# An add of two halves on GpSimd, replaced by an accumulating transfer within SBUF

## Chip, cores and metric

The kernel runs on one core of a Trainium2 chip. The metric is the device time of one execution in microseconds (us). Three runs of the kernel before gave 1817.96, 1818.72 and 1819.20 us; the median is 1818.72 us.

## What is computed

32 embedding tables are looked up for 1024 samples. A compressed interaction network with two layers runs on the result, its two outputs are summed over the embedding dimension, and three dense layers follow. The part that matters here is the second interaction layer: for each sample b and each embedding column d, all 32 fields are multiplied with the 128 outputs of layer one and contracted with a filter.

```python
e = stack([tbl_f[ids[:, f]] for f in range(32)], axis=1)      # 1024 x 32 fields x 32 dims
for W in (filter_0, filter_1):
    z = einsum('bhd,bmd->bhmd', x0, prev)                     # x0 = e
    cur = relu(einsum('bpd,pn->bnd', z.reshape(b, h * m, d), W[0]))
    prev = cur
    outs.append(cur)
z = sum(concatenate(outs, axis=1), axis=-1)                   # 1024 x 256
h = relu(concatenate([z, dense_ctx], 1) @ W_top1 + b_top1)
y = relu(h @ W_top2 + b_top2) @ W_top3
```

## The kernel before

The batch is cut into 8 blocks of 128 samples. A **slot** is one block and one embedding column d: 8 x 32 = 256 slots (SLOTS). A **tile** t is four slots (D_TILE), for which layer one is done at once: 64 tiles. The slots run in one order on all engines, each of which has its own instruction list; semaphores alone tie the lists together, and each engine works its list strictly in order.

For one slot g, TensorE (PE) multiplies the layer-one output p with the layer-two filter in 8 PSUM banks of 4 fields each, three matmuls a bank (lines 497 to 499). Of the 32 fields' partial results, each still to be scaled by that field's embedding value:

- banks 0 to 3 (16 fields) go to ScalarE (ACT). `scale_bank` (line 294) writes 16 scaled pieces of 128 x 128 into `scaled[:, g % 3]`, one semaphore step of `a_taken` a bank. There are three such buffers, and before ACT begins the first bank of slot g it waits for `folded` of slot g - 3 (line 292).
- GpSimd (POOL) folds the 16 pieces to 2 in three adds (`fold_products`): 16 to 8 (line 219), 8 to 4 (line 222), 4 to 2 into `fold[:, g % 3]` (line 227, which steps `folded`).
- banks 4 to 7 (16 fields) go to VectorE (DVE), in 16 multiply-adds (line 428). The first two of them (q = 0 and 1) start from the two folded pieces and wait for `folded` of their slot; the last sum is merged (line 434), passed through relu and added to the block's sum (line 447).

TensorE and ACT work two slots ahead of DVE (A_LEAD = 2): TensorE's list interleaves bank c for ACT of slot g + 2 with bank c for DVE of slot g. Each of the two sides has a ring of three PSUM banks.

Once a tile, DVE computes the products for layer one of a later tile (`z1_chunk`, line 389, five of them), and SP issues eight transfers: two that store the transposed embeddings of a tile to HBM (line 195) and six that read them back repeated over the partitions (`x_rep`, line 164, 256 KB each).

GpSimd's list, beside the folds: 32 gathers for block 0 ahead of the loop, then after each slot's fold two gathers of one field of block 1 (slots 0 to 15), or one gather for a later block (from slot 16 to slot 207), each an indirect transfer that GpSimd issues itself (line 212). After every 32nd slot two small adds (`fold_sum1`, lines 233 and 236) finish layer one's sum of a block. After the loop, TensorE and ACT do the dense layers; they need the last slot's sums.

Of the kernel before, what the change touches and what calls it, by code (L numbers as in the profile page):

```python
# [9 lines left out]
ALU = mybir.AluOpType  # L10
# [18 lines left out]
A_BANKS = 4  # L29
# [21 lines left out]
def build_dlrm(nc, ctx_t, ids, tables, w_top1, b_top1, w_top2, b_top2, w_top3, filt0, filt0_t, mask0, filt1, ident, out):  # L51
    es = ExitStack()
    with es:
        def sb(name, shape, dt):
            return es.enter_context(nc.sbuf_tensor(name, shape, dt))

        def sem(name):
            return es.enter_context(nc.semaphore(name))
# [19 lines left out]
        scaled = sb("scaled", [P, 3, A_UNITS, N2], F32)  # L78
# [55 lines left out]
        ya_ready = sem("ya_ready")  # L134
        yd_ready = sem("yd_ready")
        a_taken = sem("a_taken")
        halved = sem("halved")
        folded = sem("folded")
        mac = sem("mac")
# [69 lines left out]
        @block.gpsimd  # L209
        def _(pool):  # L210
            def gather(k, f):
                nc.gpsimd.indirect_dma_start(  # L212
                    emb[:, k % 3, f, :], None, tables[f],
                    bass.IndirectOffsetOnAxis(ids_sb[:, k, f:f + 1].bitcast(U32), 0)).then_inc(gathered[k % 3], 16)

            def fold_products(g):
                s = g % 3
                pool.wait_ge(a_taken, A_BANKS * (g + 1))
                nc.gpsimd.tensor_tensor(scaled[:, s, 0:8, :], scaled[:, s, 0:8, :], scaled[:, s, 8:16, :],  # L219
                                        ALU.add).then_inc(halved, 1)  # L220
                pool.wait_ge(halved, 2 * g + 1)
                nc.gpsimd.tensor_tensor(scaled[:, s, 0:4, :], scaled[:, s, 0:4, :], scaled[:, s, 4:8, :],  # L222
                                        ALU.add).then_inc(halved, 1)
                pool.wait_ge(halved, 2 * g + 2)
                if g >= 3:
                    pool.wait_ge(mac, MACS * (g - 3) + 2)
                nc.gpsimd.tensor_tensor(fold[:, s, :, :], scaled[:, s, 0:2, :], scaled[:, s, 2:4, :],  # L227
                                        ALU.add).then_inc(folded, 1)

            def fold_sum1(k):  # L230
                wide = sum1_wide[:, k % 2, :]
                pool.wait_ge(sum1_done, T_BLOCK * (k + 1))
                nc.gpsimd.tensor_tensor(wide[:, 0:2 * P], wide[:, 0:2 * P], wide[:, 2 * P:4 * P],
                                        ALU.add).then_inc(sum1_folded, 1)
                pool.wait_ge(sum1_folded, 2 * k + 1)
                nc.gpsimd.tensor_tensor(sums[:, 0, k * P:(k + 1) * P], wide[:, 0:P], wide[:, P:2 * P],
                                        ALU.add).then_inc(sum1_folded, 1)

            pool.wait_ge(ids_in, 16)
            for f in range(FIELDS):  # L240
                gather(0, f)
            for g in range(SLOTS):
                fold_products(g)

                if g < BLOCK_SLOTS // 2:
                    for f in (2 * g, 2 * g + 1):
                        gather(1, f)
                else:
                    k = (g - BLOCK_SLOTS // 2) // BLOCK_SLOTS + 2
                    f = (g - BLOCK_SLOTS // 2) % BLOCK_SLOTS  # L250
                    if k < BLOCKS:
                        if f == 0 and k >= 3:
                            pool.wait_ge(mac, MACS * BLOCK_SLOTS * (k - 2))
                        gather(k, f)
                if g % BLOCK_SLOTS == BLOCK_SLOTS - 1:
                    fold_sum1(g // BLOCK_SLOTS)

# [362 lines left out]
```

## Time and profile before

| | |
|---|---|
| median of three runs | 1818.72 us |
| profiled execution: time | 1818.83 us |
| profiled execution: span from first to last instruction | 1817.0 us |
| busy: PE / PEld / DVE / ACT / POOL | 1709.8 / 1270.7 / 1542.5 / 1272.1 / 1393.3 us |
| first add of slot 0 starts | 74.24 us |
| last fold (slot 255) ends | 1773.51 us |

PE is TensorE's matmul, PEld its weight load, which overlaps it. A busy share says how long an engine had an instruction running, and not that it decides the time: that is read from the waits and from the chain of work that ended last. GpSimd's issuing of a gather counts as busy time of POOL in this profile. "x_rep<-x_by_field" means that the instruction writes x_rep and reads x_by_field. The granted clock is TensorE's clock as a share of its full speed.

### The profile page before, as it was taken

The page shows a single profiled execution, that of the slowest core. Times are in us where ns is not written, and L with a number is a line of the kernel's source. Part 1 is how long each engine was busy: PE and PEld are TensorE (multiplying, and loading weights), DVE is VectorE, ACT ScalarE, POOL GpSimd, SP SyncE. Part 2 cuts the span into 40 slices and gives each one's busy share as a digit, 9 for nine tenths or more (in the row PEclk, how much of TensorE's full clock was granted, in tenths as well). Part 3 has the DMA queues.
Part 4 walks back from the last instruction along what each step waited for, and adds up shares of the span by engine and source line. Part 5 has one row for each costly group of instructions (what it writes and reads, how often), then busy time and mean ns, then how long its engine had stood idle before and what let it go on. Part 6 is the DMA issues. An engine that isn't in the chain of part 4 may idle for free.

```text
span 1817.0 us, 27208 instructions
## 1 busy us (share of the span) xinstructions
PE 1709.8 (94%) x6808; PEld 1270.7 (70%) x6808; DVE 1542.5 (85%) x5159; ACT 1272.1 (70%) x4315; POOL 1393.3 (77%) x1044
## 2 busy tenths in 40 slices
PE   0599999999999999999999999999999999999998
PEld 0277677777777777777777777777777777777773
DVE  0498998899889889889988998998998899889881
ACT  1377677777777777777777777777677777777772
POOL 6289888788788878878887877888788776666670
PEclk9999999999999999999999999999999999999999
DMA  4422212221221222122122212212221221221000
GB/s 109 155 59 65 80 53 66 79 75 44 78 78 53 67 79 72 48 78 78 47 73 79 72 47 79 78 46 74 80 64 55 79 76 39 76 76 59 15 1 0
DMA packets 84368, 119.45 MB, mean 66 GB/s; under 512 B 13201, under 2 KB 34321, under 8 KB 84082
## 3 DMA queue, kind: packets, MB, share of 16 engines
q1 hardware_dynamic: 75586, 112.73, 19.3%
q0 software_dynamic: 8192, 4.21, 1.6%
q8 instruction: 53, 0.87, 0.2%
q14 instruction: 105, 0.86, 0.2%
q10 hardware_dynamic: 432, 0.79, 0.1%
HBM read 109.29 MB, written 8.39 MB: 65 GB/s over the span
## 4 chain that ended last, share of the span: by engine, by line
PE 51%; DVE 36%; issue 10%; POOL 2%; ACT 1%; DMA 1%; DVEq 0%; ACTq 0%; SPq 0%
DVE acc L428 24%; PE ps L497 13%; PE ps L487 12%; PE ps L499 12%; PE ps L498 12%; DVE z L389 6%; DVE ps L428 2%; POOL emb L212 2%; DVE sum_wide L412 2%; DVE sum_rows L447 1%; DVE ps L434 1%; PE ps L491 1%; PE ps L565 1%; ACT scaled L294 1%; PE ps L559 0%
## 5 line engine op out<-in xcount | busy, mean ns | idle before, releaser
L294 ACT ACTIVATE scaled<-ps,emb 128x128 f32<-128x128 f32 x4096 | 1163.1, 372 | 339.1 <-PE ps L499 337.1
L428 DVE SCALAR_TENSOR_TENSOR acc<-ps,emb,acc 128x128 f32<-128x128 f32 x3328 | 964.5, 346 | 144.2 <-PE ps L499 141.8
L497 PE MATMUL ps<-w_lo,p_hi 128*128 128x512 f32 x2048 | 913.3, 446 | 40.7 <-DVE ps L428 32.1
L219 POOL TENSOR_TENSOR scaled<-scaled 128x1024 f32<-128x1024 f32 x256 | 615.2, 2403 | 291.5 <-ACT scaled L294 289.6
L499 PE MATMUL ps<-w_hi,p_lo 128*128 128x512 f32 x2048 | 802.7, 392 | 0.0
L498 PE MATMUL ps<-w_hi,p_hi 128*128 128x512 f32 x2048 | 801.0, 391 | 0.0
L497 PEld LDWEIGHTS ps<-w_lo,p_hi 128*128 128x128 f32 x2048 | 384.8, 188 | 218.4 <-DVE ps L428 59.5
L498 PEld LDWEIGHTS ps<-w_hi,p_hi 128*128 128x128 f32 x2048 | 385.1, 188 | 128.4 <-issue 60.1
L499 PEld LDWEIGHTS ps<-w_hi,p_lo 128*128 128x128 f32 x2048 | 384.3, 188 | 83.6
L222 POOL TENSOR_TENSOR scaled<-scaled 128x512 f32<-128x512 f32 x256 | 331.9, 1296 | 20.1
L487 PE MATMUL ps<-z,w_in 128*128 128x512 f32 x512 | 264.7, 601 | 60.8 <-DVE z L389 60.8
L212 POOL DMA_INDIRECT emb<-table,ids_sb x256 | 246.7, 964 | 48.9 <-issue 20.7
L389 DVE TENSOR_TENSOR z<-ps,x_rep 128x512 f32<-128x512 f32 x320 | 219.6, 688 | 9.8 <-ACT ps L274 9.6
L227 POOL TENSOR_TENSOR fold<-scaled 128x256 f32<-128x256 f32 x256 | 190.0, 742 | 20.1
L428 DVE SCALAR_TENSOR_TENSOR acc<-ps,emb,fold 128x128 f32<-128x128 f32 x512 | 155.8, 348 | 30.7 <-PE ps L499 28.1
L487 PEld LDWEIGHTS ps<-z,w_in 128*128 128x128 f32 x512 | 97.9, 192 | 86.7 <-issue 64.9
L280 ACT ACTIVATE half_hl<-z 128x512 fp32r<-128x512 f32 x64 | 40.3, 630 | 109.7 <-DVE z L389 109.7
L428 DVE SCALAR_TENSOR_TENSOR ps<-ps,emb,acc 128x128 f32<-128x128 f32 x256 | 90.6, 354 | 0.0
L434 DVE TENSOR_TENSOR ps<-ps,acc 128x128 f32<-128x128 f32 x256 | 75.0, 293 | 0.0
L447 DVE SCALAR_TENSOR_TENSOR sum_rows<-ps,sum_rows 128x128 f32<-128x128 f32 x248 | 71.0, 286 | 0.0
L274 ACT ACTIVATE ps<-x_rep 128x512 f32<-128x512 f32 x64 | 39.6, 619 | 38.4 <-DMA x_rep<-x_by_field 37.3
L395 DVE TENSOR_TENSOR half_hl<-z,half_hl 64x512 fp32r<-64x512 f32 x64 | 51.6, 806 | 3.3 <-ACT half_hl L280 1.4
(42 smaller groups left out, 284.6 us busy)
## 6 DMA issues: line engine op xcount, KB each, us to landing
x_rep<-x_by_field SPq DMA_DIRECT2D x381, 256.0 KB
x_by_field<-x_t SPq DMA_DIRECT2D x128, 64.0 KB
emb<-table,ids_sb POOLq DMA_INDIRECT x256, 2.4
scaled<-filt SPq DMA_DIRECT2D x1, 2048.0 KB, 11.1
t_w<-w_top SPq DMA_DIRECT2D x2, 512.0 KB
x_rep<-x_by_field ACTq DMA_DIRECT2D x3, 256.0 KB
w_in<-filt SPq DMA_DIRECT2D x1, 384.0 KB, 3.7
w_in<-filt_t SPq DMA_DIRECT2D x1, 384.0 KB, 3.8
```

The costliest lines, as they stand in the source:

```text
L212: nc.gpsimd.indirect_dma_start(emb[:, k % 3, f, :], None, tables[f], bass.IndirectOffsetOnAxis(ids_sb[:, k, f:f + 1].bitcast(U32), 0)).the ...
L219: nc.gpsimd.tensor_tensor(scaled[:, s, 0:8, :], scaled[:, s, 0:8, :], scaled[:, s, 8:16, :], ALU.add).then_inc(halved, 1)
L222: nc.gpsimd.tensor_tensor(scaled[:, s, 0:4, :], scaled[:, s, 0:4, :], scaled[:, s, 4:8, :], ALU.add).then_inc(halved, 1)
L227: nc.gpsimd.tensor_tensor(fold[:, s, :, :], scaled[:, s, 0:2, :], scaled[:, s, 2:4, :], ALU.add).then_inc(folded, 1)
L294: one = nc.scalar.activation(scaled[:, g % 3, H_BANK * c + j, :], ps[:, A_AT + n % A_RING, j * N2:(j + 1) * N2], ACT.Copy, scale=field_sca ...
L389: nc.vector.tensor_tensor(z1[:, n, :].rearrange("p (d g r) -> p g d r", d=D_TILE, g=GROUPS), by_group(ps[:, L1_BANK, :]), by_group(x_rep[: ...
L428: nc.vector.scalar_tensor_tensor(to, ps[:, D_AT + n % D_RING, j * N2:(j + 1) * N2], field_scalar(g, H_BANK * (A_BANKS + c) + j), before, A ...
L434: nc.vector.tensor_tensor(chains_end(g), chains_end(g), acc[:, g % 2, 0, :], ALU.add).then_inc(merged, 1)
L487: nc.tensor.matmul(ps[:, L1_BANK, :], w0_in[:, 0, n, :], z1[:, n, :], start=(n == 0), stop=False)
L497: nc.tensor.matmul(to, p_hi[:, t % 2, cols], w1_lo[:, c, :], start=True, stop=False)
L498: nc.tensor.matmul(to, p_hi[:, t % 2, cols], w1_hi[:, c, :], start=False, stop=False)
L499: return nc.tensor.matmul(to, p_lo[:, t % 2, cols], w1_hi[:, c, :], start=False, stop=True)
```

## The change

GpSimd's first add of a slot, which adds pieces 8 to 15 of `scaled` to pieces 0 to 7 (128 partitions x 1024 floats, 512 KB), is no longer an instruction that GpSimd computes. GpSimd issues a transfer from SBUF to SBUF that reads pieces 8 to 15 and accumulates into pieces 0 to 7. Its completion steps one of three new semaphores, `added[g % 3]`, by 16. The issue (`add_halves`) stands where the old fold began; the slot's gather or gathers come next; then the second and third add, which wait for the transfer (`fold_products`).

```diff
+        added = [sem(f"added_{n}") for n in range(3)]
...
+            def add_halves(g):
+                s = g % 3
+                pool.wait_ge(a_taken, A_BANKS * (g + 1))
+                nc.gpsimd.dma_start(scaled[:, s, 0:8, :], scaled[:, s, 8:16, :],
+                                    accum_op=ALU.add).then_inc(added[s], 16)
+
             def fold_products(g):
                 s = g % 3
-                pool.wait_ge(a_taken, A_BANKS * (g + 1))
-                nc.gpsimd.tensor_tensor(scaled[:, s, 0:8, :], scaled[:, s, 0:8, :], scaled[:, s, 8:16, :],
-                                        ALU.add).then_inc(halved, 1)
-                pool.wait_ge(halved, 2 * g + 1)
+                pool.wait_ge(added[s], 16 * (g // 3 + 1))
                 nc.gpsimd.tensor_tensor(scaled[:, s, 0:4, :], scaled[:, s, 0:4, :], scaled[:, s, 4:8, :],
                                         ALU.add).then_inc(halved, 1)
-                pool.wait_ge(halved, 2 * g + 2)
+                pool.wait_ge(halved, g + 1)
                 if g >= 3:
                     pool.wait_ge(mac, MACS * (g - 3) + 2)
                 nc.gpsimd.tensor_tensor(fold[:, s, :, :], scaled[:, s, 0:2, :], scaled[:, s, 2:4, :],
...
             for g in range(SLOTS):
-                fold_products(g)
+                add_halves(g)
                 if g < BLOCK_SLOTS // 2:
                     for f in (2 * g, 2 * g + 1):
                         gather(1, f)
...
                         gather(k, f)
+                fold_products(g)
                 if g % BLOCK_SLOTS == BLOCK_SLOTS - 1:
                     fold_sum1(g // BLOCK_SLOTS)
```

## Rows read from the trace of the kernel before

**Rows 1.** Page, busy time of each engine over the span
```profile
PE 1709.8 (94%) x6808; PEld 1270.7 (70%) x6808; DVE 1542.5 (85%) x5159; ACT 1272.1 (70%) x4315; POOL 1393.3 (77%) x1044
```

**Rows 2.** Page, chain of work that ended last, shares by engine
```profile
PE 51%; DVE 36%; issue 10%; POOL 2%; ACT 1%; DMA 1%; DVEq 0%; ACTq 0%; SPq 0%
```

**Rows 3.** Waits of GpSimd: engine, line, releaser, total us, times, longest
```profile
POOL scaled L219 <- ACT scaled L294: 289.6, 137, 30.3
```

**Rows 4.** GpSimd timeline, one settled slot (109): start us, duration us, instruction, idle before
```profile
803.82 2.39 POOL L219 TENSOR_TENSOR scaled<-scaled 128x1024 f32<-128x1024 f32 x1 [0.88 <-ACT scaled L294]
806.28 1.30 POOL L222 TENSOR_TENSOR scaled<-scaled 128x512 f32<-128x512 f32 x1
807.66 0.72 POOL L227 TENSOR_TENSOR fold<-scaled 128x256 f32<-128x256 f32 x1
808.53 0.96 POOL L212 DMA_INDIRECT emb<-table,ids_sb  x1
```

**Rows 5.** DVE timeline, first multiply-adds of slots 108 and 109
```profile
805.54 0.61 DVE L428 SCALAR_TENSOR_TENSOR acc<-ps,emb,fold 128x128 f32<-128x128 f32 x2
...
813.04 0.61 DVE L428 SCALAR_TENSOR_TENSOR acc<-ps,emb,fold 128x128 f32<-128x128 f32 x2 [0.24 <-PE ps L499]
```

**Rows 6.** GpSimd timeline, slots 4, 10 and 16, in or after the stretch with two gathers
```profile
105.89 2.37 POOL L219 TENSOR_TENSOR scaled<-scaled 128x1024 f32<-128x1024 f32 x1
...
148.28 2.41 POOL L219 TENSOR_TENSOR scaled<-scaled 128x1024 f32<-128x1024 f32 x1
150.77 1.30 POOL L222 TENSOR_TENSOR scaled<-scaled 128x512 f32<-128x512 f32 x1
152.15 0.73 POOL L227 TENSOR_TENSOR fold<-scaled 128x256 f32<-128x256 f32 x1
...
190.40 2.39 POOL L219 TENSOR_TENSOR scaled<-scaled 128x1024 f32<-128x1024 f32 x1
```

**Rows 7.** DVE timeline, first multiply-adds of slot 10
```profile
152.98 0.61 DVE L428 SCALAR_TENSOR_TENSOR acc<-ps,emb,fold 128x128 f32<-128x128 f32 x2 [0.97 <-PE ps L499]
```

**Rows 8.** Gathers (line 212): duration min/median/max in ns; issue start to landing, us
```profile
L212 POOL DMA_INDIRECT emb<-table,ids_sb x256: 940/958/1701, 3.4 to 1460.6; - x128
...
DMA to landing us min/median/max: 2.2/2.4/7.7
```

**Rows 9.** SP's stores (line 195): issue duration min/median/max in ns
```profile
L195 SPq DMA_DIRECT2D x_by_field<-x_t x128: 520/557/767, 45.9 to 1654.3; - x128
```

**Rows 10.** By 1 us windows: ..., POOL busy, granted clock, DMA busy share, GB/s
```profile
800.00:801.00 1.00, 0.97 (x4) 0.84 (x5) 1.00 (x5) 1.00 (x5) 1.00 (x1) 1.00 0.06 18
801.00:802.00 1.00, 1.00 (x4) 0.47 (x4) 0.97 (x5) 1.00 (x5) 0.77 (x3) 1.00 0.93 277
...
803.00:804.00 1.00, 1.00 (x5) 0.48 (x4) 1.00 (x5) 0.74 (x3) 0.18 (x1) 1.00 1.03 344
...
807.00:808.00 1.00, 1.00 (x5) 0.66 (x4) 0.27 (x2) 0.90 (x4) 0.92 (x2) 1.00 0.22 66
808.00:809.00 1.00, 1.00 (x5) 0.65 (x4) 0.92 (x4) 0.24 (x1) 0.85 (x2) 1.00 0.06 16
```

**Rows 11.** GpSimd timeline, first add, and the two adds at a block's end
```profile
74.24 2.36 POOL L219 TENSOR_TENSOR scaled<-scaled 128x1024 f32<-128x1024 f32 x1 [30.28 <-ACT scaled L294]
...
1566.76 0.74 POOL L233 TENSOR_TENSOR sum_wide<-sum_wide 128x256 f32<-128x256 f32 x1
...
1567.99 2.41 POOL L219 TENSOR_TENSOR scaled<-scaled 128x1024 f32<-128x1024 f32 x1
...
1772.78 0.73 POOL L227 TENSOR_TENSOR fold<-scaled 128x256 f32<-128x256 f32 x1
```

**Rows 12.** Windows of 5 and 16 us: span, PE busy, PEld, DVE, ACT, POOL, granted clock
```profile
79.00:84.00 5.00, 4.49 (x9) 2.43 (x10) 0.29 (x1) 3.55 (x14) 3.44 (x3) 0.66 0.87 274
84.00:100.00 16.00, 16.00 (x68) 12.49 (x67) 11.74 (x41) 12.10 (x42) 12.35 (x11) 1.00 0.10 29
```

**Rows 13.** TensorE timeline, first matmul after its longest gap in the loop
```profile
79.51 0.50 PE L497 MATMUL ps<-w_lo,p_hi 128*128 128x512 f32 x1 [4.34 <-ACT scaled L294]
```

**Rows 14.** Waits of SP's queue for the repeated loads
```profile
SPq L202 <- DVE z L389: 1191.3, 61, 22.8
```

## The prediction

> **What bounds the kernel now.** I first read the busy shares [rows 1]: TensorE 94%, VectorE 85%, GpSimd 77%. Then the chain that ended last [rows 2]: TensorE and VectorE share it, GpSimd has 2%, nearly all of it gathers ahead of the loop. Third, GpSimd's waits [rows 3]: it sat idle for 289.6 us ahead of line 219, waiting for ScalarE. So GpSimd is off the path, and shortening its first add by itself buys nothing in most slots. Fourth, how much room the folds have. In slot 109 the three adds run from 803.82 to 808.38 [rows 4], and VectorE's first multiply-adds of that slot start at 813.04 [rows 5]: 4.66 us of slack. Paired like this, the slots from 18 to 248 have 1.9 to 5.1 us. Fifth, the exception: slots 4 to 15, where GpSimd issues two gathers a slot. There it runs without idle time from 105.89 to 190.40 [rows 6], 84.51 / 12 = 7.04 us a slot, and the fold of slot 10 ends at 152.88, 0.10 us before VectorE uses it [rows 6, 7]. In that stretch GpSimd's serial list is the bound. This is the row that matters most: **when one turn of GpSimd's list takes longer than the others' slot, the kernel goes at GpSimd's pace.** The others' pace: from the first add of slot 16 to the end of the last fold 190.40 to 1773.51 [rows 6, 11], 240 slots, 6.60 us each.
>
> **The change, part by part.** Removed: 256 adds of 2.40 us of GpSimd's work [rows 4]. Put in their place: an issue, and a wait for the transfer. What stands behind that wait on GpSimd is everything: lines 222 and 227 of the slot, and then the issue for the next slot, since the list is worked in order. Only the slot's own gather (0.96 us, or two of them) lies between issue and wait. So the transfers of two slots never overlap, and the whole latency of each is inside GpSimd's turn. Call the turn C, from one issue to the next:
>
> - From the end of the last fold to the issue: 0.15 us, as from 808.38 to the gather at 808.53 [rows 4].
> - Issue. No plain transfer is issued by GpSimd in this trace. Nearest row: a gather, also 128 rows, 0.96 us median [rows 8]. Low end: SP's issue, 0.56 us [rows 9]. High end: 1.9 us, two gathers' worth, if each row needs a second set of descriptors for the operand that is also read. I take 0.95, the row for the same engine.
> - Latency beside issue and data. A gather of 16 KB lands 2.4 us after its issue began [rows 8], so 2.4 - 0.95 = 1.45 us.
> - Data. 512 KB (0.524 MB), with the engines busy all through. In the windows at full share the 16 engines moved 277 to 344 GB/s [rows 10]; I take 330. Low end, as if it were one copy: 0.524 / 330 = 1.6 us. An accumulate reads two operands: 3.2 us. High end, two reads and a write that don't overlap: 4.8 us. I take 3.2, as a copy's read and write already share those rows' time, and only the second read is new.
> - Collision. SP's eight transfers of a tile keep the engines busy from 801 to 807: the shares of the seven windows from 801 to 808 sum to 5.3 us (their first, fullest and last in [rows 10]). Accumulates would fill 4 x 3.2 of about 33 us of a tile, 39%; 5.3 x 0.39 / 4 = 0.5 us a slot. Low end 0, high end 5.3 / 4 = 1.3.
> - Second and third add: from 806.28 to 808.38 [rows 4], 2.1 us with the wait between them.
>
> The gathers move into the transfer's latency: 1.45 + 3.2 us cover one gather and also two (2 x 0.96 us [rows 8]). Without that cover they would cost 0.96 us each. They stand one fold earlier in the list, so no block's embeddings come later for their place. SP's queue isn't passed; its repeated loads, which share the engines with the accumulates, wait on VectorE for 1191 us in all [rows 14], so a few us more for a load are covered by the two-tile lead.
>
> Sum: C = 0.15 + 0.95 + 1.45 + 3.2 + 0.5 + 2.1 = **8.35 us**. All low ends: 5.86. All high ends: 11.7.
>
> The Trainium skill bears on the data term. Its page "Collectives: The Full Stack", section "The bandwidth ceiling: the fold count and why AG ≠ RS ≠ AR", says that a reducing transfer takes twice a copy because of two source reads, while the add itself is free. No run here shows an accumulate yet; by that rule the data term would be the 3.2 us.
>
> At 8.35 us GpSimd's turn is above the others' 6.60, so it is the bound. VectorE waits for `folded` at each slot's start and holds back TensorE through its PSUM ring. ScalarE is not late then: it is two slots ahead, and the bank that ends slot g + 2 follows VectorE's slot g - 1, so GpSimd finds its next input ready (two turns are 16.7 us, against the 7.5 us of VectorE's slot 108 [rows 5] and some 3 us of matmul and scaling). What is next late is nothing; the turns add up. The span then: 74.24 us to the first issue, 256 turns, 7 x 1.2 us for the block-end adds (1566.76 to 1567.99), which have no slack to hide in any more, and the tail from the last fold's end to the span's end, 1817.0 - 1773.51 = 43.5 us [rows 11]. That is 126.1 + 256 C. The execution lies 1.8 us above its span (1818.83 against 1817.0), and 0.1 us above the median of the runs, so time = 127.9 + 256 C. With C = 8.35: 127.9 + 2137.6 = **2265 us**. Break-even is C = (1818.8 - 127.9) / 256 = 6.60 us, the others' pace again.
>
> **The rivals.**
> (a) *The transfer fits.* If C stays under 6.60, GpSimd is never the bound, not even in slots 4 to 15, since two gathers now hide behind the transfer. That gives back 12 x (7.04 - 6.60) = 5.3 us: 1813.5 us. Place: the wait for `added`. Point of decision: issue to landing below 6.60 - 0.15 - 2.1 = 4.35 us, so with 0.95 and 1.45 kept, data and collision below 1.95 us. For it: a single copy's 1.6 us would do. Against: a second operand must be read, and the repeated loads get in the way once a tile.
> A rule of the Trainium skill would give this. Its page "DMA: Bandwidth & Descriptors", section "Anatomy of one DMA — SWDGE (gpsimd) path", puts a transfer issued by GpSimd at about 2.0 us plus its bytes at 436 GB/s. An estimate from it is 3.2 us for 512 KB counted once, below the 4.35, and 4.4 us with two reads, at the break-even. The trace's 2.4 us for a small gather agrees with its fixed part; its full-share windows are slower than its rate (277 to 344 GB/s).
> (b) *Heavy accumulates.* Two reads and a write one after another (4.8 us), an issue with half as many descriptors again (1.43 us) and a collision that grows with the transfers' share of a tile (5.3 x 0.47 / 4 = 0.6 us): C = 0.15 + 1.43 + 1.45 + 4.8 + 0.6 + 2.1 = 10.5 us, time about 2820 us. Nothing in the trace speaks against it, as it has no accumulate.
> (c) *GpSimd isn't relieved*, so the change doesn't do what it says: issuing 128 rows with a second operand takes GpSimd as long as the add took (2.4 us). C = 8.35 + 1.45 = 9.8 us, time 2637 us. Speaks against: 0.96 us for a gather, which also looks up its rows.
>
> One thing is priced at nothing: TensorE's clock. It is granted in full (2.4 GHz) in the loop; after a gap of 4.34 us it fell, to a mean of 0.66 in the next 5 us, between 1.2 and 2.4 GHz [rows 12, 13]. At 8.35 us a slot TensorE would sit idle about 2 us a slot, and a slower TensorE has the rest of GpSimd's turn as cover. In case (b) the gaps come near 4 us, but the cover grows with them.
>
> **How the numbers follow.** The forecast (C from 6.65 to 9.4) 58%; (a) 11%; (b) 24%; (c) 7%. The time is that of the forecast, 2265 us. Its own range is 1830 to 2535. For 8 times in 10 I leave out (a) and the lowest part of the forecast (12%), and what lies above (b)'s value (8%): 1880 to 2820. A measurement of this kernel can tell about 0.2% (3.6 us) from no change. Faster by more than that: 8%, from (a), whose 5.3 us is just above it. Within it: 4%, from (a) where only part of the 5.3 us comes, and from C at break-even. Slower: 88%.
>
> **What would show it.** In the new profile, idle time ahead of line 222 should be the largest wait of GpSimd, released by the transfer, about 4 us x 256 after the gather; the wait for ScalarE ahead of the issue should be gone; VectorE's multiply-adds should wait for line 227; TensorE's busy share should fall to about 75%; starts of line 222 should lie about 8.35 us apart. Issue to landing tells the cases apart: under 4.35 us is (a), 5 to 7 the forecast, over 7 is (b). An issue of 2 us or more on GpSimd is (c). The forecast is wrong if VectorE never waits for line 227.

## The result and the profile after

The changed kernel takes **2012.24 us** (median of four runs, 2009.68 to 2013.88) against 1818.34 us: the ratio is 1.107, 95% interval 1.105 to 1.109. The loss is 194 us. The forecast was slower, by 446 us: right in its sign, more than twice too large in its size, and inside its range (1880 to 2820 us). The profiled execution took 2012.11 us, with a span of 2009.4 us.

The page of the changed kernel, busy time by engine and the chain that ended last by engine; they answer to [rows 1, 2]:

```profile
PE 1795.2 (89%) x6808; PEld 1253.0 (62%) x6808; DVE 1533.6 (76%) x5159; ACT 1277.7 (64%) x4315; POOL 1011.0 (50%) x1044
...
POOL 33%; issue 29%; DVE 21%; PE 15%; DMA 1%; ACT 1%; DVEq 0%; POOLq 0%; ACTq 0%; SPq 0%
```

GpSimd's busy time fell from 1393 to 1011 us, and its share of the chain rose from 2% to 33%. It does less and decides more: most of the rest of its turn is waiting, and waiting does not count as busy. Who waits for whom (engine, line, releaser, us in total, times, longest us), the lines that matter; they answer to [rows 3]. The changed kernel's line 221 is the issue, 227 and 232 are the second and third add, 434 the multiply-add, 300 ScalarE's scaling, 505 TensorE's third matmul:

```profile
POOL scaled L227 <- DMA scaled<-scaled: 612.6, 192, 7.6
...
DVE acc L434 <- POOL fold L232: 295.3, 184, 5.4
...
POOL scaled L227 <- DVE acc L434: 184.1, 58, 5.1
...
POOL scaled L221 <- ACT scaled L300: 33.7, 7, 30.2
```

The wait for ScalarE is gone but for the start, a new wait for the transfer stands ahead of line 227, and VectorE waits for the third add 184 times, which it did not do before. The third line is a trap of the view: line 227 waits for nothing but `added`, so these 184 us too are waits for the transfer; the profile names the event that came last. The page's row for line 227 has all of them: 819.0 us of idle time ahead of it.

GpSimd's timeline, four slots, which answers to [rows 4] (start us, duration us, instruction, idle before):

```profile
803.51 0.90 POOL L221 DMA_DIRECT2D scaled<-scaled  x1
804.72 1.06 POOL L213 DMA_INDIRECT emb<-table,ids_sb  x1 [0.30 <-issue]
808.15 1.29 POOL L227 TENSOR_TENSOR scaled<-scaled 128x512 f32<-128x512 f32 x1 [2.37 <-DMA scaled<-scaled]
809.52 0.73 POOL L232 TENSOR_TENSOR fold<-scaled 128x256 f32<-128x256 f32 x1
810.20 0.92 POOL L221 DMA_DIRECT2D scaled<-scaled  x1
...
816.93 0.91 POOL L221 DMA_DIRECT2D scaled<-scaled  x1
818.15 1.05 POOL L213 DMA_INDIRECT emb<-table,ids_sb  x1 [0.31 <-issue]
822.70 1.28 POOL L227 TENSOR_TENSOR scaled<-scaled 128x512 f32<-128x512 f32 x1 [3.49 <-DMA scaled<-scaled]
824.06 0.73 POOL L232 TENSOR_TENSOR fold<-scaled 128x256 f32<-128x256 f32 x1
824.74 0.94 POOL L221 DMA_DIRECT2D scaled<-scaled  x1
...
832.72 0.92 POOL L221 DMA_DIRECT2D scaled<-scaled  x1
```

The first two turns last 6.69 and 6.73 us, with 4.64 us from issue to line 227. The next two last 7.81 and 7.98 us. What differs is SP. Its burst for this tile, from SP's timeline of the same kernel:

```profile
817.52 4.67 SPq L165 DMA_DIRECT2D x_rep<-x_by_field  x6
822.23 1.15 SPq L196 DMA_DIRECT2D x_by_field<-x_t  x2
```

The accumulates issued at 816.93 and 824.74 meet these loads, those at 803.51 and 810.20 meet nothing. Over the whole loop it is the same: from slot 20 to 247 the median turns of a tile's four slots are 7.77, 7.98, 6.72 and 6.72 us. The mean over 255 turns is 7.39 us. The time from issue to line 227 is called the **landing** below: its mean over the 256 slots is 5.29 us, and in the undisturbed slots 4.67 us (median).

### The profile page after: what moved, and what is told of

Same layout as the page of the kernel before. It is cut to its first block, busy times and chain, and to the rows that moved or that the text cites. A ratio compares the mean times of both kernels' runs of the same rounds, so it can differ in the third digit from the quotient of the medians.

```text
span 2009.4 us, 27208 instructions
## 1 busy us (share of the span) xinstructions
PE 1795.2 (89%) x6808; PEld 1253.0 (62%) x6808; DVE 1533.6 (76%) x5159; ACT 1277.7 (64%) x4315; POOL 1011.0 (50%) x1044
## 4 chain that ended last, share of the span: by engine, by line
POOL 33%; issue 29%; DVE 21%; PE 15%; DMA 1%; ACT 1%; DVEq 0%; POOLq 0%; ACTq 0%; SPq 0%
DVE acc L434 14%; POOL scaled L227 13%; POOL emb L213 7%; POOL fold L232 7%; POOL scaled L221 6%; PE ps L493 4%; PE ps L503 3%; DVE z L395 3%; PE ps L505 3%; PE ps L504 3%; DVE sum_wide L418 1%; PE ps L571 1%; DVE sum_rows L453 1%; DVE ps L434 1%; PE ps L565 0%
## 5 line engine op out<-in xcount | busy, mean ns | idle before, releaser
L503 PE MATMUL ps<-w_lo,p_hi 128*128 128x512 f32 x2048 | 947.2, 462 | 147.4 <-DVE acc L434 104.9
L227 POOL TENSOR_TENSOR scaled<-scaled 128x512 f32<-128x512 f32 x256 | 328.7, 1284 | 819.0 <-DMA scaled<-scaled 612.6
L213 POOL DMA_INDIRECT emb<-table,ids_sb x256 | 266.7, 1042 | 80.5 <-issue 76.1
L221 POOL DMA_DIRECT2D scaled<-scaled x256 | 232.1, 907 | 34.3 <-ACT scaled L300 33.7
L406 DVE SCALAR_TENSOR_TENSOR p_lo<-ps,p_hi 128x512 fp32r<-128x512 f32 x64 | 43.6, 681 | 5.7 <-ACT p_hi L292 5.7
```

What stands on the lines that cost most here:

```text
L213: nc.gpsimd.indirect_dma_start(emb[:, k % 3, f, :], None, tables[f], bass.IndirectOffsetOnAxis(ids_sb[:, k, f:f + 1].bitcast(U32), 0)).the ...
L221: nc.gpsimd.dma_start(scaled[:, s, 0:8, :], scaled[:, s, 8:16, :], accum_op=ALU.add).then_inc(added[s], 16)
L503: nc.tensor.matmul(to, p_hi[:, t % 2, cols], w1_lo[:, c, :], start=True, stop=False)
```

## The experiments

The theory that the runs below try: GpSimd's serial turn is the bound, as predicted. By itself it is 6.7 us, barely above the 6.6 us of the others, and most of the loss goes with the accumulates that meet SP's transfers. Line numbers in the fences below are those of each run's own kernel. With the changed kernel's own start and tail, time = 121 + 256 x (mean turn): 121 + 256 x 7.387 = 2012 us. This is bookkeeping and no test of the theory; it turns a mean turn into a time.

**Small loads, with a control.** From tile 2 on, six loads of 256 KB a tile became six of 32 KB; the same edit in the kernel before.

```diff
+            fields = FIELDS if t < 2 else 4
-            queue.dma_start(x_rep[:, t % 2, n, :], bass.AP(x_dram, ..., [[ROW, FIELDS], [step, S_CHUNK], [1, COLS]])
+            queue.dma_start(x_rep[0:S_CHUNK * fields, t % 2, n, :], bass.AP(x_dram, ..., [[ROW, fields], [step, S_CHUNK], [1, COLS]])
```

> The changed kernel, but from tile 2 on each of SP's six repeated loads of a tile brings 16 partitions (32 KB) instead of 128 (256 KB), so layer one works on old data; every instruction and wait stays. Theory A (GpSimd's turn is 6.7 us by itself, and the meeting of the transfer with SP's loads lifts half of the turns to about 8): nearly all turns 6.6 to 6.8 us, time 130 + 256 x 6.72 = 1850 us (1835 to 1865). Theory B (the turn is long because of the accumulate itself, and the loads only stretch some that would be long anyway): turns stay near 7.3 us on average, time above 1950 us.

> Control: the same small loads in the kernel before. Both theories: the loads are hidden there, so the time stays within 0.3% of 1818 us. If it falls by more, a part of the gain of the run beside it is not the collision's.

The control took 1818.86 us, ratio 1.000 (0.999 to 1.001): the loads are free in the kernel before. The changed kernel took 1912.99 us, ratio 1.052 (1.051 to 1.054), mean turn 7.00 us. So 99 us of the loss went with the loads' bytes. That fits neither expectation: about half of the loss stayed.

**No transfers of SP at all** from tile 2 on, to see what stayed.

```diff
-            for t in range(TILES):
+            for t in range(2):
                 store_x(t)
...
-                act.wait_ge(rep_in[t % 2], 16 * REPS * (t // 2 + 1))
+                act.wait_ge(rep_in[t % 2], 16 * REPS)
...
```

VectorE's two waits for these transfers are lowered in the same way.

> The changed kernel with none of SP's eight transfers of a tile from tile 2 on (stores and repeated loads left out, so layer one works on old data; the waits for them are met early). Theory A (what is left above a 6.7 us turn with small loads, 7.00 us on average, is still the meeting with SP's eight transfers): every turn 6.6 to 6.75 us, time 121 + 256 x 6.75 = 1849 us (1840 to 1860). Theory B (turns also grow for another reason, such as a late input or VectorE's ports): the average turn stays at 6.9 us or more, time 1890 to 1915 us.

It took 1874.89 us, ratio 1.032 (1.030 to 1.034), mean turn 6.86 us: 137 of the 194 us go with SP's eight transfers, 38 of them with the stores and the small loads that the first run had left. No run left SP's transfers out of the kernel before. The time lies between the ranges of the two theories: 214 of 255 turns are below 7 us and average 6.73 us, but 41 are longer: seven ends of blocks, the first two, and 32 others, most of which took 5.0 to 6.2 us from issue to line 227's counterpart with nothing of SP under way.

The trace of this run names what stands beside those. The profile lists packets of DMA queues that it calls "instruction". In 60 of the 256 slots such a packet was moved between issue and landing, and all 28 landings above 4.9 us are among these 60; the 196 slots without one landed in 4.78 us at most, 4.66 us on average. So these packets very likely delayed the accumulates; no run took them away to show it.

Of the 57 us that stay, the 41 longer turns make some 33 (41 x 0.8 us), and the plain turn of 6.73 us against the others' pace the rest; both are estimates from these turns.

**The same bytes at another place.** SP issues its transfers in pairs, each pair only after an accumulate has landed, so that they run while GpSimd folds and issues. Nothing is left out.

```diff
+            def landed(g):
+                sp.wait_ge(added[g % 3], 16 * (g // 3 + 1))
...
+                if first >= 0:
+                    landed(first + 3)              # ahead of the stores
...
+                    if first >= 0 and n % 2 == 0:      # first = 4 * (t - 4)
+                        landed(first + 4 + n // 2)
                     replicate(sp, t, n)
```

> The changed kernel with SP's transfers of a tile issued two at a time, each pair only once an accumulate has landed (SP waits for its semaphore), so that they run while GpSimd folds and issues; nothing is left out. Theory A (the meetings of the accumulate with SP's bursts are the larger part of the loss, and only those during a transfer count): most turns 6.7 to 6.9 us, average near the 6.86 us of the run without SP's transfers, time 1875 to 1910 us. Theory B (the same bytes on the same engines cost the same wherever they stand): average turn 7.3 to 7.4 us, time 1995 to 2020 us.

It took 1886.21 us, ratio 1.037 (1.036 to 1.039), mean turn 6.90 us. With every byte moved, 126 us of the loss are gone, as theory A had it. It is the meeting that costs, not the bytes. In all three runs the time fell by what the landings fell: the mean landing went from 5.29 us to 4.90 us (small loads), 4.74 us (no transfers of SP) and 4.80 us (other place), which times 256 is 101, 141 and 127 us, against 99, 137 and 126 us measured.

**What the accumulate costs.** A plain copy of the same 512 KB, an accumulate of 256 KB, and one of 128 KB.

```diff
-                nc.gpsimd.dma_start(scaled[:, s, 0:8, :], scaled[:, s, 8:16, :], accum_op=ALU.add)
+                nc.gpsimd.dma_start(scaled[:, s, 0:8, :], scaled[:, s, 8:16, :])                       # copy
+                nc.gpsimd.dma_start(scaled[:, s, 4:8, :], scaled[:, s, 12:16, :], accum_op=ALU.add)    # 256 KB
+                nc.gpsimd.dma_start(scaled[:, s, 6:8, :], scaled[:, s, 14:16, :], accum_op=ALU.add)    # 128 KB
```

> The changed kernel with a plain copy of the same 512 KB within SBUF instead of the accumulate (pieces 0 to 7 are overwritten instead of added to, so half of the folded sum is left out). Theory A (the second operand's read doubles the data time): issue to landing falls from 4.65 us to about 3.3 us where no load is met, the turn to about 5.4 us, under the others' 6.6; time 1810 to 1850 us. Theory B (the data time is set by descriptors or writes, and the second read is nearly free): landing 4.4 to 4.7 us, time 1980 to 2020 us.

> The changed kernel with an accumulate of 256 KB (pieces 12 to 15 into 4 to 7; pieces 8 to 11 are left out of the sum). Theory A (the transfer's time is a fixed part near 2 us with the issue, and a data part in proportion to its bytes): landing 3.3 us where no load is met, the turn 5.4 us, time 1810 to 1850 us. Theory B (a fixed time per accumulate or per partition row rules): landing above 4.2 us, time above 1900 us.

> The changed kernel with an accumulate of 128 KB (pieces 14 and 15 into 6 and 7; pieces 8 to 13 are left out of the sum), to read the landing alone. If fixed and data part are 2.19 us and 2.46 us per 512 KB, as the runs with 512 and 256 KB give: 2.8 us from issue to landing where no load is met. If the data part isn't in proportion: 3.1 us or more. Time 1812 to 1822 us in both.

Medians of the landing in the undisturbed slots: 4.67 us for the accumulate of 512 KB, 3.42 for 256 KB, 2.80 for 128 KB. The steps are 1.25 and 0.62 us: proportional, 2.5 us of data time for 512 KB and 2.17 us for the rest, issue included. The copy lands in 2.98 us, 1.69 us sooner, and 0.33 us of this is its shorter issue. The issue line of the changed kernel and that of the copy (min/median/max ns):

```profile
L221 POOL DMA_DIRECT2D scaled<-scaled x256: 842/912/979, 74.2 to 1957.9; - x128
```

```profile
L221 POOL DMA_DIRECT2D scaled<-scaled x256: 550/577/582, 73.4 to 1764.9; - x128
```

And the DMA engines at full share (span, PE, PEld, DVE, ACT, POOL, granted clock, DMA share, GB/s), first in an undisturbed accumulate of the changed kernel, then in the copy:

```profile
806.00:807.00 1.00, 1.00 (x6) 0.74 (x4) 1.00 (x4) 0.00 (x0) 0.00 (x0) 1.00 1.05 197
```

```profile
810.00:811.00 1.00, 1.00 (x6) 0.84 (x5) 1.00 (x4) 1.00 (x4) 0.49 (x1) 1.00 1.01 410
```

The profile counts an accumulate's bytes once. At 197 against 410 GB/s it takes the engines twice as long per byte. That fits a second operand that has to be read; no run separates the read from the add itself. The times are 1815.78 us (ratio 0.9986, 0.9976 to 0.9995), 1817.72 us (0.9997, 0.9988 to 1.0007) and 1815.21 us (a single execution): under the others' pace, nothing is left of the loss, though these transfers still meet SP's (median landing in the second slot of a tile 5.50, 5.99 and 5.62 us). So the meetings cost only where the turn is near the break-even.

**Gathers behind the folds again**, the transfer kept.

```diff
             for g in range(SLOTS):
                 add_halves(g)
+                fold_products(g)
                 if g < BLOCK_SLOTS // 2:
...
-                fold_products(g)
```

> The changed kernel with the slot's gathers put back behind its folds; the transfer stays as it is. Theory A (GpSimd's turn is serial and a gather costs nothing only while it stands behind the transfer's issue): slots with one gather grow by 1.2 to 1.4 us (gather and its gap), 192 of them, and 16 slots by twice that: about +290 us, time 2270 to 2330 us. Theory B (the gather in front delays the transfer, or its own descriptors, by as much as it costs behind): within 1% of 2012 us.

It took 2345.16 us, ratio 1.290 (1.288 to 1.292), 333 us above the changed kernel. GpSimd's timeline, one undisturbed turn:

```profile
816.73 1.00 POOL L221 DMA_DIRECT2D scaled<-scaled  x1
821.42 1.29 POOL L227 TENSOR_TENSOR scaled<-scaled 128x512 f32<-128x512 f32 x1 [3.70 <-DMA scaled<-scaled]
822.79 0.72 POOL L232 TENSOR_TENSOR fold<-scaled 128x256 f32<-128x256 f32 x1
823.67 1.06 POOL L213 DMA_INDIRECT emb<-table,ids_sb  x1 [0.16 <-issue]
824.68 1.00 POOL L221 DMA_DIRECT2D scaled<-scaled  x1
```

The turn is 7.95 us where it was 6.70: the gather costs nothing only behind the issue. Theory A had this, but the time is 15 us above its range. The trace has the rest: 224 gathers x 1.25 us are 280 us, and the mean landing grew from 5.29 to 5.53 us, some 60 us more from longer meetings. TensorE's granted clock fell a little here, to 0.94 on average from 100 to 2200 us; between 800 and 830 us TensorE's longest gap was 2.84 us. It can't account for the loss: GpSimd waited for ScalarE, through which a slower TensorE would reach it, only 30.1 us in all, 29.8 of them ahead of the loop.

**Taking work out of the wait: two orders that won little.** First the third add of slot g behind the issue for g + 1; then the same with SP's transfers in pairs; then the whole transfer issued one slot ahead.

```diff
                 add_halves(g)
+                if g:
+                    last_fold(g - 1)          # the third add, in the first two of these runs
...
+            add_halves(0)                     # in the third of these runs
             for g in range(SLOTS):
-                add_halves(g)
+                if g + 1 < SLOTS:
+                    add_halves(g + 1)
+                fold_products(g)
...
-                fold_products(g)
```

In the third run the gathers stand behind the folds again.

> The changed kernel with the third add of slot g moved behind the issue for slot g + 1, so that it runs while that transfer is under way; same work. Theory A (the turn is the serial sum of issue, landing and two adds): the turn loses 0.74 to 0.83 us, 7.39 to about 6.6, near the others' pace; time 1820 to 1860 us. Theory B (transfers, not GpSimd's list, are the bound, or the later third add holds VectorE back by as much): above 1950 us.

> As the run with the third add behind the next issue, and SP's transfers in pairs after a landing. Theory A (that run lost only by long meetings with the burst, up to 9.3 us from issue to landing, which the short turns can't make up as their input isn't ready earlier): turns 5.9 to 6.4 us, under the others' 6.63, so GpSimd is off the path: 1812 to 1830 us. Theory B (a third add that waits for ScalarE's next slot holds VectorE back by itself): above 1880 us.

> The changed kernel with the transfer of slot g + 1 issued ahead of the folds of slot g, gathers behind the folds; three buffers as before. Theory A (the loss is latency inside GpSimd's turn): the turn's own work is 0.9 + 2.05 + 1.35 = 4.3 us, GpSimd is off the path again and also in the 16 slots with two gathers; time 1812 to 1822 us. Theory B (512 KB accumulates and SP's loads on the same transfer engines are too much, or folds that now also wait for ScalarE's next slot come too late for VectorE): above 1850 us.

They took 1925.98 us (ratio 1.059, 1.057 to 1.060), 1907.76 us (1.049, 1.048 to 1.051) and 1977.9 us (1.088, 1.087 to 1.090): faster than the changed kernel, but far from what theory A of each gave, and none faster than the kernel before. The second and third lie in the range of theory B; the first lies between its two ranges. The reason is in the rows. The run one slot ahead, GpSimd's largest wait, then GpSimd's and VectorE's timeline of one slot:

```profile
POOL scaled L221 <- ACT scaled L301: 792.0, 246, 30.2
```

```profile
819.62 0.91 POOL L221 DMA_DIRECT2D scaled<-scaled  x1 [4.09 <-ACT scaled L301]
820.24 1.61 POOL L227 TENSOR_TENSOR scaled<-scaled 128x512 f32<-128x512 f32 x1
821.94 0.73 POOL L232 TENSOR_TENSOR fold<-scaled 128x256 f32<-128x256 f32 x1
```

```profile
822.78 0.61 DVE L435 SCALAR_TENSOR_TENSOR acc<-ps,emb,fold 128x128 f32<-128x128 f32 x2 [2.78 <-POOL fold L232]
```

The folds of a slot whose transfer landed long ago stand behind an issue that waits for ScalarE's *next* slot. GpSimd sat idle 4.09 us, and VectorE then waited 2.78 us. In an in-order list, work that is ready was put behind a wait that isn't. The run with the third add later shows it at a smaller scale: some 100 us of idle time in the loop ahead of its issue, and 124 us in which VectorE waited for the third add. The profile puts most of this idle time down to VectorE, but the issue waits for nothing other than ScalarE's `a_taken`. Its turns also met the burst worse, with up to 9.3 us of landing. Spacing SP's transfers won 18 us there, not the 100 that theory A gave, and the issue still waited over 160 us. By these rows, holding VectorE back behind a wait for ScalarE costs by itself; no run tried that alone.

**The price of the two-gather slots in the kernel before.** 24 gathers of block 1 moved into GpSimd's 30.28 us of idle time ahead of the loop [rows 11].

```diff
+            for f in range(24):
+                gather(1, f)
             for g in range(SLOTS):
                 fold_products(g)
                 if g < BLOCK_SLOTS // 2:
-                    for f in (2 * g, 2 * g + 1):
-                        gather(1, f)
+                    if g < 8:
+                        gather(1, 24 + g)
```

> The kernel before, without any accumulate: 24 of the 32 gathers of block 1 are issued ahead of the loop, where GpSimd sat idle for 30.28 us, and the other 8 one a slot in slots 0 to 7. It prices the stretch with two gathers a slot, in which GpSimd was the bound before. Theory A (those 12 slots cost 0.44 us each above the others' pace): turns of slots 4 to 15 near 6.6 us, time 1813 to 1815 us. Theory B (VectorE or TensorE sets the pace there too, or the start comes later through the gathers): 1817 us or more.

It took 1814.85 us, ratio 0.9983 (0.9974 to 0.9992): faster than both kernels, by little, and as theory A had it. GpSimd's turns of slots 4 to 15 fell from 7.04 to 6.55 us. VectorE's first multiply-adds of slots 4 and 16 start at 111.69 and 195.97 us in the kernel before and at 111.09 and 190.25 us here: the twelve slots take 79.2 us instead of 84.3, 5.1 us less. GpSimd was the bound in those slots. The first add came 3.15 us later (77.39 us), as the gathers reach into the loop's start, but this cost nothing: VectorE was 0.6 us ahead at slot 4 all the same. It is still 5.9 us ahead at slot 255; the medians differ by 3.3 us, and where the rest went stays open.

## Why the prediction was right and wrong, step by step

**The mechanism held.** GpSimd's list became the bound, VectorE waits for line 232, GpSimd no longer waits for ScalarE but for the first slots. The prediction's own formula with the measured turn, 127.9 + 256 x 7.34 = 2007 us, is within 0.3% of the result. 7.34 us is the sum of the terms in the table; the mean turn of 7.39 has the block ends in it. Two of its signs came out smaller with the shorter turn: idle time ahead of line 227 is 819 us, 3.2 us a slot and not 4, and TensorE's busy share fell to 89% and not to 75%.

| Term of the turn C | predicted, us | measured, us | from |
|---|---|---|---|
| issue | 0.95 | 0.91 | changed kernel, median |
| latency beside issue and data | 1.45 | 1.26 | 2.17 of the three sizes less the issue |
| data | 3.2 | 2.5 | the three sizes |
| meeting other transfers | 0.5 | 0.62 | mean landing 5.29 less 4.67 |
| folds and gap to the next issue | 2.25 | 2.05 | 808.15 to 810.20 |
| **C** | **8.35** | **7.34 to 7.39** | |

**The step that failed is the data term**, and in it the rate: "with the engines busy all through ... I take 330". Those windows [rows 10] showed loads from HBM, 2 KB rows spread over the partitions. The transfer here stays in SBUF, with 4 KB rows: the copy ran at 410 GB/s. Doubling was right; 2 x 0.524 MB / 0.410 gives 2.6 us instead of 3.2. The memory and the row length are not the whole of it. In the changed kernel SP's loads and stores too ran faster, here in a window in which no accumulate was moving (the last had landed at 822.70, and the next was issued at 824.74):

```profile
824.00:825.00 1.00, 1.00 (x5) 0.67 (x4) 0.10 (x1) 0.00 (x0) 0.94 (x2) 1.00 1.03 377
```

So 330 was low even for those transfers when they are queued up; how much of the step to 410 each cause makes was not tried. With 2.5 us for the data and all else as predicted the formula gives C = 7.65 us and 2086 us, a loss of 268 us: this term is 0.7 of the 1.0 us by which C was too large. Smaller misses add to it in the same direction: the latency, which was taken from a gather (0.19 us), and the folds with the gap after the last one, which was 0.15 us ahead of a gather but is none ahead of the issue (0.2 us together).

**Why 1.0 us of 8.35 cost so much.** The loss is 256 times the turn's excess over 6.60 us. The prediction had an excess of 1.75 us, the kernel has some 0.75. A 12% error in the turn is a factor of 2.3 in the loss. The prediction worked out this break-even but put its effort into bounding the turn, not the excess.

**The meetings** were priced nearly right in size (0.5 against 0.62 us, 0.55 of it SP's) but not in weight. With the turn so close to the break-even, 137 of 194 us go with those of SP's transfers, so what was entered as a small addition is the larger part of the loss; a data term of half the size removes the loss as well. That they depend on where the transfers stand, the prediction did not say: 7.39 us fell to 6.90 us with the same bytes. The packets of the instruction queues it did not have at all.

**The gathers' cover** held: 1.25 us a slot without it (7.95 against 6.70), against 0.96 predicted; the gap around the gather was left out.

**The rivals.** (a) was nearer than its 11% suggest: undisturbed landing is 4.67 us against its point of decision, 4.35. The estimate from the Trainium skill's page "DMA: Bandwidth & Descriptors", section "Anatomy of one DMA — SWDGE (gpsimd) path", was 4.4 us with two reads. The measured 4.67 us is closer to it than to the 5.6 us of the sum without meetings. The reason given against it, the rate of the full-share windows, was the step that failed. The Trainium skill's page "Collectives: The Full Stack", section "The bandwidth ceiling: the fold count and why AG ≠ RS ≠ AR", puts a reducing transfer at half a copy's rate because of its two source reads. The trace agrees, with 197 against 410 GB/s. (a)'s 5.3 us for the two-gather slots hold there: in the copy and the two smaller accumulates VectorE went from slot 4 to slot 16 in 5.1 to 5.4 us less than before. The totals show only 0.9 to 3.4 us of it, and the smallest of these is not clear of no change. (b) and (c) are out: the data took 2.5 us and not 4.8, and the issue 0.91 us.

**TensorE's clock**, priced at nothing, stayed at 0.994 on average.

## What to carry to other kernels

When an engine that was off the path gets a wait in its in-order list, price its whole turn, and put the effort into the difference from the pace of the bound: near that point a few tenths of a microsecond decide. Take a transfer's rate from windows in which the DMA engines are full throughout, from the same two memories if there is such a row, and look at what else uses these engines at the same moment; moving the other transfers into the gap took back two thirds of this loss. Giving an engine less to do doesn't help if it has to wait for the result, and reordering helps little where what moves ahead itself waits.

## What was not expected of the hardware

- An accumulate takes GpSimd longer to issue than a copy of the same shape: 0.91 against 0.58 us.
- A single meeting can cost as much as a whole landing: in the run with the third add later, the landing went from 4.7 us to 9.3 us when the burst was queued just ahead of the accumulate.
- An add on record while GpSimd is still issuing saves no time: in the run one slot ahead line 227 starts 0.29 us before the issue ends and takes 1.61 us instead of 1.29 us, which is 1.32 us from the issue's end.
- Packets of the instruction queues stand beside long landings: without SP's transfers, all 28 landings above 4.9 us had one in them, and none of the 196 landings without one reached 4.8 us.
